# A two-layer decoder on one core: where the second layer's attention copies its keys and values, and when it turns its cross-attention output

**Profile.** How to read it: one execution, slowest core, us unless ns; L and a number is a source line. 1 busy time by engine, 2 the same in 40 slices (tenths; PEclk the granted TensorE clock), 3 DMA queues, 4 the chain that set the end, 5 groups by cost and what they waited for, 6 DMA issues and landing times. The chain is left out here.

```text
span 1328.6 us, 29173 instructions
## 1 busy us (share of the span) xinstructions
PE 1169.6 (88%) x10358; PEld 897.6 (68%) x10359; DVE 504.3 (38%) x1247; ACT 512.5 (39%) x1291; POOL 427.7 (32%) x542
## 2 busy tenths in 40 slices
PE   5889898999888779999987888888866999999998
PEld 2567676776645437777755666666644989989997
DVE  1216454554375012233335555665349000000322
ACT  1314545445332113333324644565521334333342
POOL 2022021031036881677743444211104300020243
PEclk9879899999998959999998988999967999999999
DMA  5029909021071433565453100010006665555583
GB/s 181 17 77 360 317 18 340 27 66 65 9 261 68 133 128 114 148 190 150 148 202 138 39 23 28 18 34 1 2 4 222 208 202 164 173 184 180 178 258 101
DMA packets 115225, 171.87 MB, mean 129 GB/s; under 512 B 17424, under 2 KB 92800, under 8 KB 113664
## 3 DMA queue, kind: packets, MB, share of 16 engines
q1 hardware_dynamic: 88640, 127.15, 29.2%
q0 software_dynamic: 9696, 26.75, 6.2%
q10 hardware_dynamic: 16784, 16.49, 3.7%
HBM read 105.07 MB, written 65.27 MB: 128 GB/s over the span
## 5 line engine op out<-in xcount | busy, mean ns | idle before, releaser
L2516 PE MATMUL bank<-m_XGT,m_w 128*128 128x128 f32 x1248 | 149.0, 278 | 2.1 <-issue 2.1
L2516 PEld LDWEIGHTS bank<-m_XGT,m_w 128*128 128x128 f32 x1248 | 145.5, 195 | 3.1 <-issue 3.0
L2530 PE MATMUL bank<-w,m_HT 128*128 x624 | 141.0, 379 | 0.0
L2530 PEld LDWEIGHTS bank<-w,m_HT 128*128 128x128 f32 x624 | 115.7, 190 | 14.1
L1552 PE MATMUL bank<-m_W,m_XGT 128*128 x316 | 114.4, 487 | 12.0 <-issue 7.6
L2348 ACT ACTIVATE m_HT<-bank,m_b 128x128 f32<-128x128 f32 x312 | 88.9, 370 | 90.7 <-PE bank L2516 72.7
L1169 POOL DMA_INDIRECT GA<-ys,r_pos x64 | 64.5, 1008 | 62.7 <-DVE m_US L1494 44.0
L1412 ACT ACTIVATE m_XGT<-bank 128x256 f32<-128x256 f32 x79 | 30.3, 384 | 138.1 <-DVE m_US L1494 88.3
L1552 PEld LDWEIGHTS bank<-m_W,m_XGT 128*128 128x128 f32 x316 | 56.4, 199 | 34.4 <-issue 18.6
L1486 DVE TENSOR_TENSOR m_H<-bank,m_SG 128x176 f32<-128x176 f32 x79 | 27.0, 341 | 138.1 <-ACT m_SG L1416 107.0
L1350 POOL DMA_INDIRECT xs<-X,r_pos x64 | 64.0, 999 | 33.4 <-DVE r_pos L1055 18.3
(11 more groups left out here) (361 smaller groups left out, 2409.9 us busy)
## 6 DMA issues: line engine op xcount, KB each, us to landing
m_w<-in_m_w SPq DMA_DIRECT2D x35, 1024.0 KB
xs<-zeros SPq DMA_DIRECT2D x1, 10112.0 KB, 33.9
ys<-zeros SPq DMA_DIRECT2D x1, 10112.0 KB, 35.8
ys<-m_US ACTq DMA_DIRECT2D x79, 128.0 KB
m_GS<-xs SPq DMA_DIRECT2D x72, 128.0 KB
w<-in_m_w SPq DMA_DIRECT2D x8, 1024.0 KB, 17.2
m_W<-in_w SPq DMA_DIRECT2D x2, 2816.0 KB, 12.9
xs<-zeros SPq DMA_DIRECT2D x1, 4992.0 KB, 19.5
```

Source lines behind the costliest of these rows:

```text
L2516: last = nc.tensor.matmul(BU[i][:, c * P:(c + 1) * P], w1[:, b, m, lo:lo + P], XGT[:, b % 2, m * P:(m + 1) * P], start=m == 0, stop=m == K ...
L2530: last = nc.tensor.matmul(BY[b % 2][:, 0:DIM], HT[:, b % 2, c, :], w2[:, bass.ds(e, 1), c, :], start=c == 0, stop=c == CH - 1)
```

**Old kernel.**

- median of 3 runs: 1341.3 us (1330.38 to 1344.49)
- the profiled execution: 1330.38 us, its span 1328.6 us
- granted TensorE clock, mean: 0.935
- busy over the span: PE, DVE, ACT, POOL: 88%, 38%, 39%, 32%
- the attention stage of layer 1: about 692 to 950 us of the span; one round takes some 32 us
- busy from 853 to 886 us (one round): PE, DVE, ACT, POOL: 29.32, 20.00, 19.19, 6.59 us

**Computes.**

```python
# reshapes and the projections' names are cut
def _L1_attn_ref(x, Wq, Wk, Wv, Wo):      # 16 query heads of 16 channels, 4 key/value heads
    scores = jnp.einsum('bqhgd,bkhd->bhgqk', q, k) * scale
    scores = jnp.where(causal_mask, scores, -jnp.inf)
    w = jax.nn.softmax(scores, axis=-1)
    y = jnp.einsum('bhgqk,bkhd->bqhgd', w, v)
    return y.reshape(b, t, H * D) @ Wo

def _L1_xattn_ref(x, context, Wq, Wk, Wv):  # 32 heads of 8 channels, q and k RMS-normed
    q, k = _rmsnorm(q), _rmsnorm(k)
    attn = jax.nn.softmax(jnp.einsum('bhnd,bhmd->bhnm', q, k) * scale, axis=-1)
    return jnp.einsum('bhnm,bhmd->bhnd', attn, v)

x = _layernorm(x + _L1_attn_ref(x, ...))
x = _layernorm(x + _L1_xattn_ref(x, ctx_2048, ...))
x = _layernorm(x + _L1_ffn_ref(x, ...))    # its router starts in the same stage of the kernel
```

**Modification.** Two copies move from VectorE to ScalarE: the masked keys `KMS` (before the copies to `WT`) and the values `VS` (after them). The four transposes of `xb_out` move ahead on TensorE, from behind the turning of the softmax's weights to behind the query projection, and the order of the shared banks follows. On VectorE the residual sum of `xb_out` and its moments now stand between the softmax of score banks 0 and 1 and that of banks 2 and 3.

```diff
--- before.py
+++ after.py
@@ -1605,17 +1605,16 @@
         uses += [("xb_qtr", j)] * has(j)
         uses += [("xb_otr", i - 2)] * has(i - 2)
         uses += [("sa_q", i + 1)] * has(i + 1)
+        uses += [("xb_out", i - 2)] * has(i - 2)
         uses += [("xb_ktr", j)] * has(j)
-        uses += [("sa_k", i + 1)] * has(i + 1)
-        uses += [("xb_out", i - 2)] * has(i - 2)
-        uses += [("sa_v", i + 1)] * has(i + 1)
+        uses += [("sa_k", i + 1), ("sa_v", i + 1)] * has(i + 1)
         uses += [("r1_logit", 0)] * (i == PAIRS + 1)
         uses += [("r1_xtr", i - 2)] * has(i - 2)
         uses += [("sa_otr", i)] * has(i)
         uses += [("r1_h", i - 2)] * has(i - 2)
         uses += [("sa_out", i), ("xb_xtr", i), ("xb_q", i)] * has(i)
     uses += [("r1_logit", 1)]
-    pj = Banks(es, nc, "l1_pj_", PJ, [(u, "D" if u[0] in ("sa_k", "sa_v", "sa_out", "xb_out", "xb_q", "r1_logit") else "A") for u in uses])
+    pj = Banks(es, nc, "l1_pj_", PJ, [(u, "D" if u[0] in ("sa_out", "xb_out", "xb_q", "r1_logit") else "A") for u in uses])
 
     def sem(name):
         return es.enter_context(nc.semaphore("l1_" + name))
@@ -1801,11 +1800,32 @@
                         turned_pair(("xb_ktr", j), KT[:])
                     if has(i):
                         exps(i, (2, 3))
+                    if has(i + 1):
+                        use = ("sa_k", i + 1)
+                        pj.wait_full(act, use)
+                        for a in range(2):
+                            last = nc.scalar.activation(
+                                KMS[:, :, :, a, :].rearrange("p m s q -> p (m s) q"),
+                                pj.bank(use)[:].rearrange("p (c q) -> p c q", q=SEQ), ACT.Copy, scale=par[:, a:a + 1])
+                        last.then_inc(pj.emptied["A"], 1)
                     if has(i):
                         for r in range(RG):
                             act.wait_ge(pt_full.sem, pt_full.at(i, r))
                             nc.scalar.activation(WT[:, r].rearrange("p c q -> p (c q)"), SB[r][:],
                                                  ACT.Copy).then_inc(pt_used.sem, 1)
+                    if has(i + 1):
+                        use = ("sa_v", i + 1)
+                        if i < 0:
+                            act.wait_ge(zeroed, 3)
+                        pj.wait_full(act, use)
+                        for a in range(2):
+                            half = slice(a * SEQ, (a + 1) * SEQ)
+                            last = nc.scalar.activation(
+                                VS[half, (i + 1) % 2, :, :, :, a * 17:a * 17 + 16].rearrange(
+                                    "p t s (v i) d -> p (t s v) i d", i=2),
+                                pj.bank(use)[half, 0:2 * P].rearrange("p (v d) -> p v d", d=16).unsqueeze(
+                                    2).broadcast_to([SEQ, 16, 2, 16]), ACT.Copy)
+                        last.then_inc(pj.emptied["A"], 1)
                     if has(j):
                         cross_exps(j, 0, range(RG))
                     if i == PAIRS + 1:
@@ -1833,8 +1853,6 @@
                     if has(i):
                         if has(i - 2):
                             act.wait_ge(xo_full.sem, xo_full.at(i - 2, 1))
-                        else:
-                            act.wait_ge(zeroed, 3)
                         for a in range(2):
                             half = slice(a * SEQ, (a + 1) * SEQ)
                             last = nc.scalar.activation(
@@ -1915,18 +1933,7 @@
                                                 R[:, 0].rearrange("p t h -> p (t h)").unsqueeze(2).broadcast_to(
                                                     [P, 2 * H32, D32]), ALU.mult).then_inc(pj.emptied["D"], 1)
                     if has(i):
-                        softmax(i, range(RG))
-                    if has(i + 1):
-                        use = ("sa_k", i + 1)
-                        pj.wait_full(dve, use)
-                        for a in range(2):
-                            last = nc.vector.tensor_scalar(
-                                KMS[:, :, :, a, :].rearrange("p m s q -> p (m s) q"),
-                                pj.bank(use)[:].rearrange("p (c q) -> p c q", q=SEQ), par[:, a:a + 1], None, ALU.mult)
-                        last.then_inc(pj.emptied["D"], 1)
-                    if has(i):
-                        dve.wait_ge(k_squared.sem, k_squared.at(i))
-                        head_sums(1, SQK, k_summed)
+                        softmax(i, (0, 1))
                     if has(i - 2):
                         use = ("xb_out", i - 2)
                         pj.wait_full(dve, use)
@@ -1938,19 +1945,10 @@
                         last.then_inc(pj.emptied["D"], 1)
                         pj.wait_emptied(dve, use)
                         moments(2, i - 2)
-                    if has(i + 1):
-                        use = ("sa_v", i + 1)
-                        if i < 0:
-                            dve.wait_ge(zeroed, 3)
-                        pj.wait_full(dve, use)
-                        for a in range(2):
-                            half = slice(a * SEQ, (a + 1) * SEQ)
-                            last = nc.vector.tensor_copy(
-                                VS[half, (i + 1) % 2, :, :, :, a * 17:a * 17 + 16].rearrange(
-                                    "p t s (v i) d -> p (t s v) i d", i=2),
-                                pj.bank(use)[half, 0:2 * P].rearrange("p (v d) -> p v d", d=16).unsqueeze(
-                                    2).broadcast_to([SEQ, 16, 2, 16]))
-                        last.then_inc(pj.emptied["D"], 1)
+                    if has(i):
+                        softmax(i, (2, 3))
+                        dve.wait_ge(k_squared.sem, k_squared.at(i))
+                        head_sums(1, SQK, k_summed)
                     if has(i - 2):
                         apply(2, i - 2)
                     if NORMED <= i + 2 < PAIRS:
@@ -2061,6 +2059,16 @@
                         pj.wait_emptied(pe, ("sa_xtr", i + 1))
                         channels(("sa_q", i + 1), XT, wq)
                     if last_rounds:
+                        busy(nc, SB[0], fx.ones[:], 1, 2 if has(j) else 4)
+                    if has(i - 2):
+                        use = ("xb_out", i - 2)
+                        pj.before_fill(pe, use)
+                        pj.wait_emptied(pe, ("xb_otr", i - 2))
+                        for c in range(4):
+                            last = nc.tensor.transpose(pj.bank(use)[:, c * P:(c + 1) * P],
+                                                       OT2[:, c // 2, c % 2].rearrange("p s q -> p (s q)"), fx.ident[:])
+                        last.then_inc(pj.full, 1)
+                    if last_rounds:
                         busy(nc, SB[0], fx.ones[:], 1, 2)
                     if has(j):
                         pe.wait_ge(k_normed.sem, k_normed.at(j))
@@ -2074,16 +2082,6 @@
                                 last = nc.tensor.transpose(SB[r][:, c * P:(c + 1) * P], W[:, r, c * P:(c + 1) * P],
                                                            fx.ident[:])
                             last.then_inc(pt_full.sem, 1)
-                    if last_rounds:
-                        busy(nc, SB[0], fx.ones[:], 1, 2 if has(j) else 4)
-                    if has(i - 2):
-                        use = ("xb_out", i - 2)
-                        pj.before_fill(pe, use)
-                        pj.wait_emptied(pe, ("xb_otr", i - 2))
-                        for c in range(4):
-                            last = nc.tensor.transpose(pj.bank(use)[:, c * P:(c + 1) * P],
-                                                       OT2[:, c // 2, c % 2].rearrange("p s q -> p (s q)"), fx.ident[:])
-                        last.then_inc(pj.full, 1)
                     if has(i + 1):
                         use = ("sa_v", i + 1)
                         pj.before_fill(pe, use)
```

**Estimate beforehand.** TensorE's list was taken to bound the kernel: six rounds losing 2.5 us (15 us), two losing about 1 us each, less 4 us from a lighter VectorE, about +13 us. Predicted 1354 us, range 1337 to 1369.

**After the run.** The kernel now needs 1.1% more time.

The changed kernel took 1350.99 us (median of 20 runs, 1337.33 to 1365.47) against 1337.01 us for the kernel before (20 runs, 1323.54 to 1353.19). The ratio is 1.011, 95% interval 1.0081 to 1.0139: slower by about one per cent. Run again on another occasion it took 1350.91 us against 1341.10 us, ratio 1.0052 (1.0012 to 1.0093). The ratios leave out executions that were disturbed, the medians count all; that is why 9.8 us between the second pair of medians stand beside a ratio of half a per cent.

The account below looks back on a forecast made before the run.

Parts of the forecast that it names:

- TensorE's list sets the pace: TensorE in the attention stage: busy for all but some 4 us of a 32 us round, so any wait lengthens it.
- Exponentials late by about 1.4 us, keys 1.0 us, together 2.5 us: Ahead of the WT copies: last exponential ends near 800.8 us, key copies add 1.0, cross scores start about 2.5 us late.
- ScalarE runs its list in order: ScalarE: two key copies, about half a microsecond each, add 1.0 us before the WT copies end, at about 803.9 us.
- Six rounds with xb_out at 2.5 us, 15 us: Rounds having xb_out and the softmax together: six, each losing 2.5 us at the cross scores, 15 us in all.
- About 1 us for each of the two rounds without xb_out: The two rounds without xb_out were said to lose about 1 us each.
- A lighter VectorE gives 4 us back: VectorE, some 2.8 us a round lighter, ends waits on layer norm and self-attention output: 4 us gained in all.
- The sum: Whole kernel: losses in the rounds less VectorE's gain give about +13 us, predicted 1354 us.
- The other side: Score banks have slack in other rounds, lighter VectorE removes norm waits (5.5 us): near 1332 us; over 1% faster given 0.12.

**Why the prediction came out as it did.**

**The main cause.** The changed kernel puts two things ahead of ScalarE's copies to WT, whose last one TensorE needs before it may write the cross-attention scores: two copies of the keys (1.25 us), and exponentials that end 1.06 us later because VectorE now works on xb_out between the halves of the softmax. TensorE, which before waited there once in the stage, for 0.3 us, now waits 1.45 us in each of six rounds and 0.92 us in a seventh, and an undisturbed round takes 32.06 us instead of 30.04. With the keys alone put back on VectorE it took 30.91 us, with the order alone put back 31.09 us, and with neither (only the values moved) 30.00 us. Undoing the parts one at a time gives 1.15 and 0.97 us, together 2.12 us where the whole is 2.02. Against this stands a gain in two rounds: the second block of cross scores no longer crawls beside GpSimd's row gathers, which had cost some 4 us in each.

**TensorE's list sets the pace.** The forecast held that whatever makes TensorE wait lengthens the round. Right. The busy time of TensorE in the round is the same (26.36 and 26.41 us), and the delay at the cross scores, 2.15 us, arrives at the end of the round as 2.02.

**Exponentials late by about 1.4 us, keys 1.0 us, together 2.5 us.** Right in kind, a little high in size: 1.06 us and 1.25 us, together 2.15 us at the cross scores and 2.02 us in the round. The forecast let the exponentials end at 800.8 instead of 799.4. In an undisturbed round VectorE began the sum of xb_out 7.26 us after the self-attention scores where the forecast had 7.5, and ended the last softmax at 11.71 where it had 12.1. The key copies were taken to be as cheap as a WT copy, 0.51 us each in an unbroken row of four; a pair took 1.25 us.

**ScalarE runs its list in order.** The forecast put the key copies' whole time in front of the copies to WT. In the Trainium skill, the page "TensorE: Matmul & The Clock Gate", section "Architectural detail: the array is 16× 32×32, not 1× 128×128", calls the queues of ScalarE and VectorE strict FIFO. The trace agrees: the first two banks of turned weights were ready at 864.39 us and their copy began at 866.87, behind two exponentials and the key copies.

**Six rounds with xb_out at 2.5 us, 15 us.** This step failed. It read one round and multiplied it by six, and the round that was read was itself one of two exceptions. In rounds 2 and 3 the kernel before took 6.5 us more than in an undisturbed round. Some 4 us of that were the second cross scores, which took 5.0 to 5.4 us instead of 1.12 beside GpSimd's row gathers; the rest goes with half clock (a mean of 0.91). The changed kernel moves the gathers ahead with the norm of xb_out. These two rounds became shorter by 5 to 7 us together (73.2 to 68.3 and 66.3 us) where 5 us longer was forecast. With only the gathers moved in the kernel before, they fell to 61.2 us, at a mean clock of 1.00 and 0.95, and the kernel became 0.6% faster. The rows of the crawl were in the same timeline as those that the sum was made from. A smaller miss in the same product: the last of the six rounds makes no keys, so only the later exponentials could delay it, and TensorE waited 0.92 us there instead of 1.45.

**About 1 us for each of the two rounds without xb_out.** They lost 0.2 to 0.3 us (round 0) and 2.0 to 2.2 us (round 1). Round 0 has no cross-attention yet, so no cross scores that the keys could delay. In round 1 the cross scores came 1.1 to 1.2 us later, close to the forecast; the rest goes with half clock (a mean of 0.95 against 1.00).

**A lighter VectorE gives 4 us back.** Wrong in size. With the values alone off VectorE an undisturbed round took 30.00 us, against 30.04 before. In the changed kernel TensorE's wait for VectorE ahead of the self-attention output (0.52 us) was exchanged for one on ScalarE (0.37 us), and the waits on the layer norm went from 5.5 to 4.3 us in all.

**The sum.** 13 us were forecast for the mechanism and 14 us measured between the medians, but not by the parts named. In the first of two profiles of the changed kernel the attention stage grew by 5.9 us: 0.3 us in round 0, 2.0 in round 1, minus 7.0 in rounds 2 and 3, 0.8, 2.0 and 5.0 in rounds 4 to 6, where half clock falls in different places, and 2.7 in rounds 7 and 8. At equal mean clock (10 us for each 0.01 of it, fitted over all executions) the change costs 5.6 to 6.3 us in two comparisons, and the stage is 5.9 and 7.0 us longer in two profiles. Another 3 to 4 us would go with a mean clock lower by 0.003 to 0.004. That difference is only about two standard errors, so it is not shown; the prediction did not speak of the clock. The rest of the first comparison's 14 us lies within its interval: the second one found 9.8 us between the medians. That the total came near owes to errors that cancelled: no gather effect (10 to 12 us too much loss in rounds 2 and 3), a credit for VectorE that did not come, and no clock term. That is luck in the total, beside a mechanism that held in size to within half a microsecond a round.

**The other side.** The strongest way to a faster kernel was that the score banks have slack elsewhere. In the undisturbed round before, the WT copies ended at 869.22 us and the cross scores began at 869.43, so there was 0.2 us of it at most, and after the change TensorE waited there seven times, up to 1.5 us. A way to a faster kernel did exist, the gathers; it was not the one named.

**What to carry to other kernels.**

Before an operation is moved to the engine that is less busy, look at what stands behind it in that engine's list: the same key copies cost 1.15 us a round ahead of the copies that TensorE waits for, and nothing behind them, in a gap of 1.4 us. When a loss per round is multiplied by the number of rounds, lay the rounds side by side first; rounds of unequal length (30.0 and 36.6 us here) have different limits. And a reordering moves what hangs on it on the other engines too: here a norm on GpSimd, and behind it gathers that slowed TensorE.

**What the runs showed of the hardware.**

While GpSimd issued four indirect gathers (5 us), in the kernel before, TensorE's small matmuls came in bursts of about five, 0.75 us apart, and the second block of cross scores took 5.0 us instead of 1.12. The bursts began 1.5 us after the first gather and ended 0.9 us after the last. Larger or fewer instructions at that time were not slowed visibly: with the gathers early, the weights' transposes and the key product beside them took 1.18 and 1.99 us as elsewhere. Nor are gathers beside small matmuls enough by themselves: in the changed kernel the 32 matmuls of the values ran at 801.93 us, amid the gathers (799.28 to 804.13), in 1.15 us as elsewhere. With the order put back, the crawl fell on the self-attention products instead (6.4 us for 2.06), and the round was as long (37.2 us).

What the two share is open. The Trainium skill, page "Runtime: NRT & Kernel Launch", section "Instruction fetch mechanics", says that instructions are fetched by DMA in blocks of 16 KiB on a queue of the sequencer's own. The trace agrees on the size for one of its two instruction queues (76 packets and 1.25 MB, 16.4 KB each; the other one's 29 packets average 8.3 KB). Whether the gathers' packets delay such fetches no run here shows.
